# Mixing the keys of a gated layer element by element in the tail, and sharing the first row of a scan between two engines

## What was changed

In the last gated layer ScalarE makes a second scaled copy (`OLD_K`), VectorE a second mixed row (`MIX_K`), and TensorE multiplies that once with the plain key weights. The last row's normalising stays where it was, in the turn of row 4. In the scan layer VectorE finishes row 0's norm in place of GpSimd and normalises two of its four tiles, ScalarE the two others; the loads of `CONVD` and `INP` are issued ahead of row 1's; and TensorE runs eight products, which nobody reads, before it waits for the weights.

```diff
--- before.py
+++ after.py
@@ -831,9 +831,9 @@
                     @block.sync
                     def _(sp):
                         load_sums(sp, 0)
-                        load_sums(sp, 1)
                         sp.dma_start(CONVD[:], conv_diag).then_inc(weights_in, 16)
                         sp.dma_start(INP[:], in_proj).then_inc(weights_in, 16)
+                        load_sums(sp, 1)
                         sp.dma_start(MIX[:], head_mix).then_inc(weights_in, 16)
                         sp.dma_start(OUTP[:], out_proj).then_inc(weights_in, 16)
                         sp.wait_ge(weights_in, 64)
@@ -894,6 +894,12 @@
                                     x_summed(dve, c)
                                 some_wait(dve, ln.ready, c - 1)
                                 ln.stats(dve, c, lambda u: X[:, bass.ds(c * TPB + u, 1), :])
+                            if c == 0:
+                                ln.finish(dve, nc.vector, 0)
+                                dve.wait_ge(ln.ready, 1)
+                                for u in range(2, TPB):
+                                    nc.vector.tensor_scalar(XN[:, 0, u, :], X[:, u, :], ln.rstd(0, RMS, u),
+                                                            ln.minus(0, RMS, u), ALU.mult, ALU.add).then_inc(xn_ready, 1)
                             if b is not None and b > 0:
                                 finished_stats(b - 1)
                             if b is not None:
@@ -1030,12 +1036,12 @@
                             if d is not None:
                                 logits_copy(d)
                             if c is not None:
-                                normalise_new(c, range(3))
+                                normalise_new(c, range(3 if c > 0 else 2))
                             if a is not None:
                                 act.wait_ge(dt_low, a + 1)
                                 some_wait(act, dt_ready, a)
                                 nc.scalar.activation(LDT[:], EDT1[:], ACT.Ln).then_inc(dt_ln, 1)
-                            if c is not None:
+                            if c is not None and c > 0:
                                 normalise_new(c, range(3, TPB))
                             if a is not None:
                                 grown(a, range(1))
@@ -1061,7 +1067,10 @@
                                 some_wait(pool, x_plus, (c - 1) * TPB)
                                 if c >= LAG + 2:
                                     pool.wait_ge(xf_ready, (c - LAG - 1) * TPB)
-                                ln.finish(pool, nc.gpsimd, c)
+                                if c == 0:
+                                    pool.wait_ge(ln.ready, 1)
+                                else:
+                                    ln.finish(pool, nc.gpsimd, c)
                                 nc.gpsimd.tensor_scalar(R1P[:, h, :], ln.roots[:, h, LN:LN + TPB], 1.0, None,
                                                         ALU.add).then_inc(r1_ready, 1)
                             elif b is not None:
@@ -1072,7 +1081,8 @@
 
                     @block.tensor
                     def _(pe):
-                        pe.wait_ge(weights_in, 64)
+                        for _ in range(8):
+                            nc.tensor.matmul(mp[:], IDENT, CT[:, CONST["cos"]], start=True, stop=True)
 
                         def turn_final(d):
                             pe.wait_ge(xf_ready, (d + 1) * TPB)
@@ -1100,6 +1110,8 @@
                             ah = 1 - h
                             d = b - 2 if b is not None and b >= 2 else None
                             if a is not None:
+                                if a == 0:
+                                    pe.wait_ge(weights_in, 64)
                                 pe.wait_ge(clipped, a + 1)
                                 some_wait(pe, xc_ready, a)
 
@@ -1186,7 +1198,7 @@
                 Z2 = tile("Z2", [P, 2, 1 + S])
                 KR, KA, R2 = (tile(s, [P, 2, S]) for s in ("KR", "KA", "R2"))
                 TMP = tile("TMP", [P, S])
-                OLD_R, MIX_R = (GB[:, i * TPB:(i + 1) * TPB, :].rearrange("p t d -> p (t d)") for i in range(2))
+                OLD_K, OLD_R, MIX_K, MIX_R = (GB[:, i * TPB:(i + 1) * TPB, :].rearrange("p t d -> p (t d)") for i in range(4))
 
                 score = [ps(f"{n}score{i}", [P, 2, S], F32, c) for i in range(2)]
                 scoret = [ps(f"{n}scoret{i}", [P, S], F32, c) for i in range(2)]
@@ -1435,7 +1447,11 @@
                             ln2.stats(dve, b, b % 2, lambda u: X[:, b * TPB + u, :])
 
                         def shift_mix(b):
-                            dve.wait_ge(old_ready, b + 1)
+                            dve.wait_ge(old_ready, 2 * b + 1)
+                            some_wait(dve, k_done, b)
+                            nc.vector.scalar_tensor_tensor(out=MIX_K, in0=Z2[:, b % 2, 1:], scalar=MU_K, in1=OLD_K,
+                                                           op0=ALU.mult, op1=ALU.add).then_inc(mix_ready, 1)
+                            dve.wait_ge(old_ready, 2 * b + 2)
                             some_wait(dve, r_done, b)
                             nc.vector.scalar_tensor_tensor(out=MIX_R, in0=Z2[:, b % 2, 1:], scalar=MU_R, in1=OLD_R,
                                                            op0=ALU.mult, op1=ALU.add).then_inc(mix_ready, 1)
@@ -1630,11 +1646,11 @@
 
                         def z2_copy(b):
                             act.wait_ge(turned2, b + 1)
-                            some_wait(act, mix_ready, b - 1)
-                            some_wait(act, k_done, b - 1)
+                            some_wait(act, mix_ready, 2 * (b - 1))
                             nc.scalar.activation(Z2[:, b % 2, 1:], tp2[:], ACT.Copy).then_inc(z2_ready, 1)
                             act.wait_ge(z2_ready, b + 1)
-                            some_wait(act, mix_ready, b)
+                            some_wait(act, mix_ready, 2 * b)
+                            nc.scalar.activation(OLD_K, Z2[:, b % 2, 0:S], ACT.Copy, scale=VEC[:, 6:7]).then_inc(old_ready, 1)
                             nc.scalar.activation(OLD_R, Z2[:, b % 2, 0:S], ACT.Copy, scale=VEC[:, 5:6]).then_inc(old_ready, 1)
 
                         def gates(b):
@@ -1845,13 +1861,12 @@
 
                         def gate_project(b):
                             h = b % 2
-                            pe.wait_ge(z2_ready, b + 1)
+                            pe.wait_ge(mix_ready, 2 * b + 1)
                             if b == 0:
                                 pe.wait_ge(max_done, STEPS * NP)
                             some_wait(pe, ka_ready, b - 1)
-                            nc.tensor.matmul(kp2[:, h, :], WK[:, 0, :], Z2[:, h, 1:], start=True, stop=False)
-                            nc.tensor.matmul(kp2[:, h, :], WK[:, 1, :], Z2[:, h, 0:S], start=False, stop=True).then_inc(k_done, 1)
-                            pe.wait_ge(mix_ready, b + 1)
+                            nc.tensor.matmul(kp2[:, h, :], FW[:, 1, :], MIX_K, start=True, stop=True).then_inc(k_done, 1)
+                            pe.wait_ge(mix_ready, 2 * b + 2)
                             some_wait(pe, r_ready, b - 1)
                             for u in range(TPB):
                                 last = nc.tensor.matmul(rp2[:, h, u * P:(u + 1) * P], MIX_R[:, u * P:(u + 1) * P], FW[:, 0, :],
```

## What the kernel has to compute

```python
# the last layer: x = x + 0.5 * gated(layernorm(x))
x_prev = concat([zeros((B, 1, C)), x[:, :-1, :]], axis=1)
xr = mu_r * x + (1.0 - mu_r) * x_prev
xk = mu_k * x + (1.0 - mu_k) * x_prev
r = sigmoid(einsum('btc,dc->btd', xr, W_r))
k = einsum('btc,dc->btd', xk, W_k)
out = r * einsum('btc,dc->btd', square(relu(k)), W_v)

# the start of the scan layer (its input is layernorm(x))
xn = rmsnorm(x, norm_scale)
xc = causal_conv4(xn) + conv_b
xc = xc * sigmoid(xc)
dt_raw, v, gate_raw = split(xc @ in_proj_w, 3)
```

## Where the time went without the edit

| what | us |
|---|---|
| median of 3 runs (lowest to highest) | 1183.42 (1182.2 to 1188.17) |
| profiled execution: its own time / its span | 1183.95 / 1182.1 |
| busy over the span: PE, PEld, DVE, ACT, POOL | 981.8, 733.8, 685.5, 716.5, 447.9 |
| tail, one row: PE in 1155 to 1159 and in 1159 to 1163 | 4.00 of 4.00 each |
| tail, one row: PE pieces: transposition, keys with row, keys with shifted row, gates, values | 0.44, 0.86, 0.86, 0.89, 0.89 |
| tail, mean of one 128x512 instruction on DVE: mixing, square, gate times value, residual sum | 0.748, 0.684, 0.679, 0.692 |
| tail, mean of one 128x512 instruction on ACT: copy of the transposed row, scaled copy, relu, tanh | 0.598, 0.722, 0.595, 0.599 |
| ACT normalising one 128x128 tile of the tail's last row | 0.506 |
| granted clock of PE (1.00 is 2.4 GHz): 262 to 275, 275 to 290, 290 to 296, 296 to 300 | 0.80, 0.50, 0.70, 1.00 |
| the same in all of the tail to 1175 | 1.00 |
| small instruction of the norm's finish: on POOL, on DVE | 0.20, 0.16 to 0.17 |

### One profiled run, no edit

How to read it: one execution, slowest core, us unless ns; L and a number is a source line. 1 busy time by engine, 2 the same in 40 slices (tenths; PEclk the granted TensorE clock), 3 DMA queues, 4 the chain that set the end, 5 groups by cost and what they waited for, 6 DMA issues and landing times. The chain is left out here.

```text
span 1182.1 us, 20492 instructions
## 1 busy us (share of the span) xinstructions
PE 981.8 (83%) x6636; PEld 733.8 (62%) x6636; DVE 685.5 (58%) x1514; ACT 716.5 (61%) x1294; POOL 447.9 (38%) x950
## 2 busy tenths in 40 slices
PE   4469999992777762899999736899999999999998
PEld 4369999981334441899999723455555555555556
DVE  7954333332789858343333247776777666767626
ACT  2257777752678860777777453466657566565675
POOL 0057777772133210777777601131331313121012
PEclk9999999995889965799999958999999999999999
DMA  9312211123011000112212242535253342424202
GB/s 294 109 37 53 52 53 52 52 51 98 20 28 54 18 28 1 48 50 52 53 53 52 47 143 92 145 99 151 68 148 100 104 120 81 133 80 139 66 18 72
DMA packets 83095, 92.02 MB, mean 78 GB/s; under 512 B 20336, under 2 KB 53744, under 8 KB 82928
## 3 DMA queue, kind: packets, MB, share of 16 engines
q1 hardware_dynamic: 71928, 68.39, 19.7%
q0 software_dynamic: 9984, 20.47, 6.8%
q10 hardware_dynamic: 1080, 1.87, 0.5%
HBM read 61.05 MB, written 30.67 MB: 78 GB/s over the span
## 5 line engine op out<-in xcount | busy, mean ns | idle before, releaser
L1612 ACT ACTIVATE a_PT<-a_scoret 128x512 f32<-128x512 f32 x320 | 185.5, 602 | 154.8 <-PE a_scoret L1796 117.5
L596 DVE TENSOR_TENSOR m_H<-m_up,m_G 128x512 f32<-128x512 f32 x156 | 107.9, 691 | 204.3 <-PE m_up L702 140.9
L577 POOL DMA_INDIRECT m_XB<-xs_scratch,m_TOKEN x156 | 152.1, 975 | 156.7 <-POOLq L340 109.8
L1398 DVE TENSOR_REDUCE a_RAW<-a_score 128x4 f32<-128x1024 f32 x128 | 154.9, 1215 | 95.1 <-PE a_score L1786 63.1
L565 POOL DMA_INDIRECT ys_scratch<-m_Y,m_PLACE x156 | 154.7, 992 | 53.7 <-issue 45.4
L1796 PE MATMUL a_scoret<-a_QPAD,a_K 128*128 128x512 f32 x320 | 150.7, 472 | 4.5 <-ACT a_PT L1612 2.7
L1783 PE MATMUL a_score<-a_KPAD,a_Q 128*128 128x512 f32 x320 | 147.2, 466 | 8.1 <-DMA a_KPAD<-qk_scratch 5.6
L719 PE MATMUL m_yp<-W,m_H 128*128 x1248 | 152.2, 275 | 1.9 <-DVE m_H L596 1.9
L719 PEld LDWEIGHTS m_yp<-W,m_H 128*128 128x128 f32 x1248 | 146.3, 192 | 2.2 <-issue 2.2
L194 POOL TENSOR_TENSOR a_ln_m<-a_ln_ST 128x4 f32<-128x4 f32 x20 | 4.4, 222 | 353.7 <-DVE a_ln_ST L163 353.7
L661 ACT ACTIVATE m_WC<-WHI 128x1024 fp32r x78 | 82.7, 1061 | 33.2 <-PE m_up L702 32.3
(11 more groups left out here) (357 smaller groups left out, 2102.4 us busy)
## 6 DMA issues: line engine op xcount, KB each, us to landing
c_GB<-ys_scratch SPq DMA_DIRECT2D x32, 256.0 KB, 3.4
a_Q<-qk_scratch SPq DMA_DIRECT2D x32, 256.0 KB
a_K<-qk_scratch SPq DMA_DIRECT2D x31, 256.0 KB
qk_scratch<-a_HI SPq DMA_DIRECT2D x28, 256.0 KB, 3.4
a_KPAD<-qk_scratch SPq DMA_DIRECT2D x126, 48.0 KB
a_QPAD<-qk_scratch SPq DMA_DIRECT2D x124, 48.0 KB
WLO<-in_w_dram SPq DMA_DIRECT2D x2, 2048.0 KB, 13.0
qk_scratch<-a_LO SPq DMA_DIRECT2D x14, 256.0 KB, 3.7
```

Source lines behind the costliest of these rows:

```text
L577: nc.gpsimd.indirect_dma_start(XB[:, i % IN, t, :], None, XS, bass.IndirectOffsetOnAxis(ap=TOKEN[:, at:at + 1], axis=0)).then_inc(rows_in[ ...
L596: nc.vector.tensor_tensor(H[:, i % 2, half, :], up[half][:], G[:, half, :], ALU.mult).then_inc(h_ready, 1)
L1398: nc.vector.tensor_reduce(out.rearrange("p o j -> p (o j)"), read, axis=AX.XY, op=ALU.max).then_inc(max_done, 1)
L1612: nc.scalar.activation(PT[:, s % 2, u, :], scoret[u % 2][:], ACT.Exp, scale=SCALE).then_inc(exp_done, 1)
```

## On the chip

Run time stayed within half a per cent, down by 0.49%.

| | before | after |
|---|---|---|
| median (lowest to highest), 20 runs each | 1184.01 (1181.4 to 1191.94) | 1180.2 (1173.96 to 1184.94) |
| span of the profiled execution | 1182.1 | 1173.2 |

The ratio is 0.9951, 95% interval 0.9931 to 0.9971: about 5.8 us faster, 3.4 to 8.2. The means of the 20 executions, 1185.3 and 1179.5 us, have the same ratio; the medians differ by only 3.8 us (0.32%), because the executions of before fall into two groups, twelve from 1181.4 to 1184.2 and eight from 1185.5 to 1191.9, and their median lies at the top of the lower one. By the measure of 0.5% (5.9 us) the change doesn't count as faster, and the interval reaches to both sides of that line.

A forecast was written before the change was run, and what follows sets the result against it. It took TensorE to bound the tail before, VectorE after, and a serial chain to bound the scan's start. From 1183.4 us, 1.3 for the tail and 2.5 for the scan's start came off: 1179.6 us, range 1176.3 to 1183.2.

The forecast's parts named there:

- The limit of a tail row moves from TensorE to VectorE: Tail: TensorE would need 3.08 us a row in place of 3.94, so VectorE, with a second mixing, would set the pace.
- A row then takes 3.65 us: Tail: VectorE's five instructions sum to 3.55 us, about 3.65 with hand-overs, so a row gains 0.3 us, not 0.86.
- The first rows and the last give nothing, 1.3 us in all: Tail: six rows give 1.8 us, first rows and last nothing, last row's normalising costs about 0.3 back; tail 1.3 less.
- The norm's finish saves 1.2 us and the two tiles 0.8 us: Scan's start: some 14 small steps on VectorE save 1.2 us, normalising two tiles on another engine 0.8 us.
- The 0.08 us a step: Scan's start: each of some 14 small steps of the norm's finish saves about 0.08 us on VectorE, 1.2 us together.
- The unread products save a third of 1.7 us, since the clock falls again before the convolution: Scan's first convolution: full clock would save 1.7 us; products end some 4 us before it, so only 0.5 us is counted.
- Nothing later absorbs it: Scan: the 2.5 us gained at its start should reach the whole kernel, since row 0 leads all later rows.

## Review

### Why the prediction was right in the time, and where its sizes were off

The measured outcome, about 5.8 us (0.49%, interval 3.4 to 8.2 us) faster, is made up of two separate gains. With the scan's change alone the kernel was 0.33% faster (ratio 0.9967, 3.9 us), with the tail's change alone 0.16% (ratio 0.9984, 1.9 us), and the product of the two is the ratio of the whole, 0.9951, more closely than intervals of 0.002 to either side let one expect. In the traces the scan stage is 4.4 us shorter and the tail 1.9. The larger cause is the shorter serial start of the scan: its first convolution began 12.4 to 12.8 us after the stage's first instruction in place of 15.1 to 15.3. The prediction was 3.8 us faster in all, 2.5 in the scan and 1.3 in the tail, 1179.6 us, and the measured median is 1180.2 us; the direction and the time were right, and both gains were put too low. That the median lies only 0.6 us from the forecast is in part luck: the ratio of the runs stands for 5.8 us.

- **"The limit of a tail row moves from TensorE to VectorE."** Right in rows 2 to 5. TensorE's 3.94 us a row became 3.24, VectorE had no idle time in those rows, and with one unread product put back the rows were 3.94 us apart again.
- **"A row then takes 3.65 us."** This is the term of the tail that was mis-sized. It added up the durations of VectorE's five instructions, 3.55 us, and put hand-overs on top. But VectorE starts the next instruction before the recorded end of the last: five of 0.68 to 0.74 us started 0.60 to 0.71 us apart. A row gained 0.7 us, not 0.3. The trace of before had the pace already. There the residual sum, mixing, square, gating product and residual sum followed one another 0.60, 0.67, 0.60 and 0.71 us apart, which with a second mixing makes an estimate of 3.25 us:

```profile
1155.29 0.69 DVE L1457 SCALAR_TENSOR_TENSOR X<-a_TMP,X 128x512 f32<-128x512 f32 x1
...
1155.89 0.74 DVE L1440 SCALAR_TENSOR_TENSOR c_GB<-a_Z,VEC,c_GB 128x512 f32<-128x512 f32 x1
...
1156.56 0.68 DVE L1446 TENSOR_TENSOR a_KA<-a_score,a_KR 128x512 f32<-128x512 f32 x1
...
1157.16 0.68 DVE L1453 SCALAR_TENSOR_TENSOR a_TMP<-a_R,a_scoret 128x512 f32<-128x512 f32 x1
...
1157.87 0.69 DVE L1457 SCALAR_TENSOR_TENSOR X<-a_TMP,X 128x512 f32<-128x512 f32 x1
```

- **"The first rows and the last give nothing, 1.3 us in all."** The tail gained 1.9 us, in every execution with it (34.7 us in place of 36.6). The forecast's own terms, 1.8 us less 0.3, are 1.5, and what took it to 1.3 isn't said there. The loss on the way was larger than thought. By the starts of the key products, the way to row 2 took 0.55 us more than before, from row 2 to row 5 2.0 us less, to row 6 0.4 us more, and from there to the end 0.8 us less. TensorE, which never waited there before, waits 0.8 and 1.0 us for the mixing of rows 0 and 2. At the last row's normalising VectorE stood idle for 1.1 us, where the forecast took 0.3 us off: 0.8 of it was GpSimd's finish of that row's norm, which the forecast left out. With two of its three Newton rounds left out the tail took 33.9 us in place of 34.7. Before, the finish lasted 8.95 us and had 1.6 us to spare; with the second mixing on VectorE it lasts 10.97 us. An estimate from these figures: at 8.95 us it would have ended before ScalarE's turn, so the 0.8 us is the price of its getting slower.
- **"The norm's finish saves 1.2 us and the two tiles 0.8 us."** Right in kind, a little low. The finish took 2.8 us in place of 4.35, 1.6 us less. Normalising took 0.9 us in place of 1.65, and the way from its start to the convolution 2.9 in place of 4.1, of which 0.4 us is the transpositions at full clock. The 0.08 us a step isn't worked out in the forecast: the lengths of the steps, 0.20 on GpSimd and 0.16 to 0.17 on VectorE, give 0.04. The saving lies in the starts, up to 0.30 us apart on GpSimd and 0.07 to 0.20 on VectorE.
- **"The unread products save a third of 1.7 us, since the clock falls again before the convolution."** Not contradicted, and too small to show. The whole change without them had the ratio 0.9956 in place of 0.9951, 0.6 us, inside the intervals, and the products alone gave 0.9995. In the traces the scan stage took 150.4 to 151.8 us in four executions with them and 152.3 in the one without, since a first convolution that was 1.3 to 3.0 us shorter was followed, in three of the four, by a second that was 1.3 to 1.4 us longer. Three of four executions with the products and the norm on VectorE lost the clock within the convolution (5.37 us), one kept it (3.67 us); with only one of the two, or neither, the convolution took 5.15 to 6.67 us.
- **"Nothing later absorbs it."** Right: the scan stage from its first instruction to its last gating product took 150.4 and 151.8 us with the scan's change and 155.8 and 155.2 without, 4.4 us less on average, against 2.5 forecast; in all it was 150.4 to 152.3 us in five executions with the scan's edits and 154.6 to 155.8 in three without. Of this 2.6 us had been gained before the first convolution. The rest goes with the eight convolutions, whose length follows the clock: in the execution of before the fourth row's took 6.49 us at a fallen clock, and 3.70 to 4.34 in the others. That this last part is due to the change and not to when the clock happened to fall isn't shown.

The 8.9 us between the two profiled spans are then 5.4 us in the scan stage, 1.9 in the tail, 2.2 in the stretch between, less 0.6 us by which the scan began later. The stretch between, where no line was edited, took 707.6 to 709.9 us in the five executions with the scan's change and 710.1 to 712.4 in the three without, 2.5 us less on average. Whether the change causes this is open. All of it can hardly be the change's: with 4.4 and 1.9 it would make 8.8 us, above the 8.2 that the timing allows, and the profiled executions with the scan's change were among the faster of theirs (1175.0 us, with a median of 1180.2).

### What to carry to other kernels

Where an engine is full, take its pace from start to start in the timeline of before, not from the sum of durations; here that overstated a row by 0.3 us, almost half of the gain. When work moves off the bottleneck, look at the ends of the loop too: the first rows wait for the new step, and a slow side chain (here 11 us of GpSimd for one row's norm) that had slack gets none. Where one stage's gain is near the scatter of the rest, compare the untouched stretches too, since profiles of two kernels can differ there by as much as the change is worth. Judge products that are there to hold the clock by several executions, since one profile can show the lucky case.

### What the runs showed of the hardware

GpSimd's finish of the last row's norm takes longer when VectorE runs more instructions that read two tiles in SBUF. In the kernels with the old tail it lasted 8.95 us, with the new one 10.97, with the same 24 small instructions; with one unread product put back, so that rows were 3.94 us apart again, 10.23. Those that took 0.2 us before (here `a_ln_m` L195, first of before, then of after) now take 0.55 to 0.73 us more often, 11 of the 24 in place of 6. Each is shown behind the VectorE instruction that was running:

```profile
1153.97 0.68 DVE L1446 TENSOR_TENSOR a_KA<-a_score,a_KR 128x512 f32<-128x512 f32 x1
1154.07 0.20 POOL L195 TENSOR_TENSOR a_ln_m<-a_ln_ST 128x4 f32<-128x4 f32 x1
```

```profile
1146.31 0.75 DVE L1456 SCALAR_TENSOR_TENSOR c_GB<-a_Z,VEC,c_GB 128x512 f32<-128x512 f32 x1
1146.41 0.71 POOL L195 TENSOR_TENSOR a_ln_m<-a_ln_ST 128x4 f32<-128x4 f32 x1
```

At the scan's start before, with VectorE idle, every such instruction of row 0's norm took 0.19 to 0.24 us on GpSimd. The Trainium skill, page GPSIMD Engine Reference, section Specifications, says that GpSimd shares its interfaces to SBUF with VectorE and contends with VectorE instructions that read two SBUF inputs. The traces agree. Over the eight executions the finish of the last row has 184 such instructions. All 67 slow ones (0.50 to 0.74 us) started 0.03 to 0.31 us after the start of a mixing or a residual sum, which read two tiles in SBUF, and ended 0.05 to 0.09 us after it did. Of the 117 quick ones (0.19 to 0.23 us) only one started during such an instruction; beside the square and the gating product, each with one input in PSUM, all were quick.

The clock also fell in the middle of dense work. In three executions the first convolution began at 2.4 GHz (weight loads of 0.19 us) and after 0.5 to 1.1 us went on at 1.2 GHz (0.32 to 0.34 us), though TensorE had no gap from there on; what lay before, from the end of the unread products, was 4.0 to 4.2 us with only four transpositions. In the one execution that kept the clock this was 3.4 us, because its products ran longer at 1.2 GHz and ended later. Whether that decided it, one execution can't show. The Trainium skill, page TensorE: Matmul & The Clock Gate, section What's actually happening, says that the number of slow matmuls differs from run to run with the phase of the chip's activity monitor. The trace agrees: the same code took 3.67 us in one execution and 5.37 in three.
